# A two-hop graph kernel on one core: the second product's y part behind the packing, and ScalarE's drains one pair later

## The chip, the core and the metric

The kernel runs on one core of a Trainium2 chip. The metric is device time in microseconds. One core has TensorE (PE, matrix products; its weight loads are shown as PEld), VectorE (DVE), ScalarE (ACT), GpSimd (POOL) and SyncE (SP, which here only issues transfers), all reading one on-chip memory; matrix products land in eight PSUM banks. Each engine takes its instructions in the order in which they are written, and waits on semaphores that other engines raise.

## What is computed

`adj` is an 8192 x 8192 matrix of zeros and ones in 32-bit floats (268 MB), `x` is 8192 x 64.

```python
deg = clip(sum(adj, axis=1) + 1, 1)
out = relu(concat([x, (adj @ x + x) / deg]) @ W + b)
y   = layernorm(x + out / max(norm(out), 1e-12))
h   = y
for k in range(2):
    h = tanh(concat([adj @ h, h], axis=1) @ W1[k])
result = layernorm(y + h)
```

So there are three products with the same matrix. The second needs `y`, whose rows come from the first, and the third needs the result of the second.

## The kernel before

The matrix is read from memory once. Rows and columns are cut into 8 x 8 blocks of 1024 x 1024. A row J of blocks is read in the order `ORDERS[J]`; k is the place in that order and I = `ORDERS[J][k]` the column block. The code calls one block a **pair** (g = 8J + k), since it is done in two **steps** (h = 0 and 1, 512 matrix rows each; step number s = 2k + h). A block comes in four **pieces** of 1 MB, two to a step, into a buffer of six slots (`raw`, SLOTS = 6). SP issues the transfer of a piece when DVE has marked it and ACT has counted it six pieces earlier (L318, L319).

Phase 1 (the first 774 us of the profiled execution) does this for each pair:

- DVE `mark` (L826) turns each piece into bytes `marks`; ACT `count` (L369) counts its nonzeros, as a check on the input.
- PE `pack` (L548) packs the marks of one step by 32 small products into `ps_pack`; when both steps are there, DVE saves them (`save_pack`, L833, the CAST) and `expand` (L847, eight instructions) spreads the bits into `planes`, of which two pairs are kept.
- PE `multiply_x` (L598) adds 32 products per step to `accx` (the first product: h = 0 or 1 are its two halves). Where I < J, y of the rows of block I is already known, and `multiply_y` (L622) adds 8 products of 512 columns per step to `accy`, for the second product. Such a pair is called a **lower** pair here. Of row J exactly J pairs are lower: 0 in row 0, 7 in row 7, 28 of 64. In every row from 1 on the last pair (k = 7) is lower.

PE runs one pair behind the packing: after step h of pair g it packs step h of pair g + 1. DVE and ACT thus work on the pieces of pair g + 1 while PE multiplies pair g.

Beside this, the row that has just ended is finished while the next one runs. With `place` = 2k + h in row J, DVE calls `sum_x` for row J - 1 at place 1 (it reads `accx`, banks 0 to 2; bank 0 waits on `product_done` for the first step of the last pair, banks 1 and 2 for the second), then the parts of `finish_one` (normalisation of y) at the places in `FINISH`, and `save_own` at place 15. POOL takes the roots. PE turns y of row J - 1 (`turn_y`, L555, k = 5) and multiplies it with its weights (`weigh_y`, L643 and L646, k = 6, 8 products in row 1 and 16 in the others). ACT drains `accy` of row J - 1 to `agg` (`save_y`, L382) and copies the turned y (`save_y_turn`, L391).

Phase 2 has no reads of the matrix: DVE expands the kept bits again into `ring` (L997) and PE multiplies (L704) the rest of the second and the whole third product. On its way in, PE waits in `check_sums` (L683) for DVE, which first finishes row 7.

The order of work is written out by hand in the program of each engine; no scheduler changes it.

Of the kernel before, what the change touches and what calls it, by code (L numbers as in the profile page):

```python
# [20 lines left out]
NB = N // BLK  # L21
# [5 lines left out]
STEPS = 2 * NB  # L27
# [68 lines left out]
TURN_PAIR = 5  # L96
# [4 lines left out]
def gnn_kernel(nc, x, adj, w0, b0, w1, out):  # L101
# [3 lines left out]
    with ExitStack() as ctx:  # L105
# [54 lines left out]
        mean = sb("mean", [P, TB], F32)  # L160
# [32 lines left out]
        product_done = sem("product_done")  # L193
# [161 lines left out]
        def _(act):  # L355
# [9 lines left out]
            def count(piece):  # L365
                act.wait_ge(raw_landed[piece % SLOTS], 16 * (piece // SLOTS + 1))
                if piece > 1:
                    act.wait_ge(counted, piece - 1)
                act.activation(signs[:, piece % 2, :], raw[:, piece % SLOTS, :].bitcast(U32), ACT.Sign,  # L369
                               accum_out=nonzero[:, piece:piece + 1]).then_inc(counted, 1)  # L370
# [7 lines left out]
            def save_y(J, h):  # L378
                act.wait_ge(product_done, products_until(J, h))
                if J > 1:  # L380
                    act.wait_ge(y_weighed, J)
                act.activation(agg[0][:, h * HALF:(h + 1) * HALF], accy[:, h, :], ACT.Copy,  # L382
                               scale=1.0 / (BIT * Y_SCALE)).then_inc(y_saved, 1)
# [10 lines left out]
            for J in range(NB):  # L394
                for k in range(NB):
                    piece = 4 * (J * NB + k)
                    count(piece)
                    if J > 1 and k == 1:
                        save_y(J - 1, 1)
                    count(piece + 1)  # L400
                    if J == 0 and k == 0:
                        save_x_turn(1)
                    count(piece + 2)
                    if J == 0 and 0 < k < NB - 1:
                        save_x_turn(k + 1)
                    if J > 1 and k == 0:
                        save_y(J - 1, 0)
                    if J > 0 and k == TURN_PAIR + 1:
                        save_y_turn(J - 1)
                    count(piece + 3)  # L410

            def save_sum(m, h):
                act.wait_ge(unit_done, CLOSED[m, h] + 1)
# [122 lines left out]
        def _(pe):  # L536
# [43 lines left out]
            def multiply_x(J, s):  # L580

                k, h = divmod(s, 2)
                I = ORDERS[J][k]
                pe.wait_ge(planes_ready, J * NB + (k + 1))
                if J == 0:
                    pe.wait_ge(x_ready, 2 * k + 2)
                    if s == 0:
                        pe.wait_ge(ones_ready, 1)
                        pe.wait_ge(ident8_ready, 1)
                elif s == 0:  # L590
                    pe.wait_ge(x_saved, BANKS * J)
                pass_wait(pe)
                last = k == NB - 1
                at = 2 * ((J * NB + k) % 2) + h
                for a in range(TB):
                    for q in range(QH):
                        tile = 4 * h + q
                        mm = pe.matmul(row_products(tile), planes[:, at, a, q * P:(q + 1) * P],  # L598
                                       parts[:, I * TB + a, 0:PARTS], start=k == 0 and a == 0 and tile % 3 == 0,
                                       stop=last and I != J and a == TB - 1, skip_group_check=True)  # L600
                if I == J:
                    for q in range(QH):
                        mm = pe.matmul(row_products(4 * h + q), ident8[:, :],
                                       parts[:, J * TB + 4 * h + q, 0:PARTS], start=False, stop=last,
                                       skip_group_check=True)
                return mm

            def multiply_y(J, s):

                k, h = divmod(s, 2)  # L610
                I = ORDERS[J][k]
                begins = I == 0
                ends = all(i >= J for i in ORDERS[J][k + 1:])
                pe.wait_ge(y_ready, I + 1)
                if begins and J == 1:
                    pe.wait_ge(x_ready, 2 * NB)
                elif begins:
                    pe.wait_ge(y_saved, 2 * (J - 2) + (h + 1))
                pass_wait(pe)
                at = 2 * ((J * NB + k) % 2) + h  # L620
                for a in range(TB):
                    mm = pe.matmul(accy[:, h, :], y_pair[:, I * TB + a, :], planes[:, at, a, :], start=begins and a == 0,  # L622
                                   stop=ends and a == TB - 1, skip_group_check=True)
                return mm
# [10 lines left out]
            def weigh_y(J):  # L635

                pe.wait_ge(weights_landed, WEIGHTS)
                pe.wait_ge(y_turn_saved, J + 1)
                if J > 0:
                    pe.wait_ge(y_saved, 2 * J)  # L640
                for tile in range(TB):
                    at = ps_epi[:, tile * D:(tile + 1) * D]
                    mm = pe.matmul(at, featT[:, tile // 2 * P:(tile // 2 + 1) * P], w_y_self[:, tile % 2], start=True,  # L643
                                   stop=J == 0, skip_group_check=True)
                    if J > 0:
                        mm = pe.matmul(at, agg[0][:, tile * P:(tile + 1) * P], w_y[:, :], start=False, stop=True,  # L646
                                       skip_group_check=True)
                mm.then_inc(y_weighed, 1)

            def multiply(J, s):  # L650
                mm = multiply_x(J, s)
                if ORDERS[J][s // 2] < J:
                    mm = multiply_y(J, s)
                mm.then_inc(product_done, 1)

            turn_x(0)
            pack(0, 0)
            weigh_x(0)
# [2 lines left out]
            weigh_x(1)  # L661
            for g in range(PAIRS):
                J, k = divmod(g, NB)
                multiply(J, 2 * k)
                if g + 1 < PAIRS:
                    pack((g + 1) // NB, 2 * ((g + 1) % NB))
                if J == 0 and k < NB - 2:
                    turn_x(k + 2)
                if J > 0 and k == TURN_PAIR:
                    turn_y(J - 1)  # L670
                if J > 0 and k == TURN_PAIR + 1:
                    weigh_y(J - 1)
                multiply(J, 2 * k + 1)
                if g + 1 < PAIRS:
                    pack((g + 1) // NB, 2 * ((g + 1) % NB) + 1)
                if J == 0 and k < NB - 2:
                    weigh_x(k + 2)

            def check_sums():

# [137 lines left out]
        def _(dve):  # L818
# [62 lines left out]
            def finish_one(J, name, half=None):  # L881
# [52 lines left out]
                if name in LINKS:  # L934
# [1 line left out]


            FINISH = {2: ("least", "recip", "scale"), 3: ("own", "square"), 4: ("first",), 6: ("relu",),
                      7: ("resid", "mean"), 8: ("center", "square2"), 9: ("second",), 11: ("norm",),
                      12: ("high", "low")}  # L940

            def save_own(J):

                dve.wait_ge(y_weighed, J + 1)
                if J == NB - 1:
                    dve.wait_ge(ranged, RANGED)
                dve.tensor_copy(own[:, J, :], ps_epi[:, :]).then_inc(own_saved, 1)

            dve.memset(ones[:, :], 1.0).then_inc(checked, 1)
            def beside(g, second):  # L950

                J, k = divmod(g, NB)
                place = 2 * k + second
                if J == 0:
                    if place == 0:
                        dve.wait_ge(consts, 2)
                        dve.tensor_scalar(ident8[:, :].bitcast(U8), ident[:, :], 64.0, None, ALU.mult
                                          ).then_inc(ident8_ready, 1)
                        dve.wait_ge(own_weights_landed, OWN_WEIGHTS)
                    elif place == 1:  # L960
                        split_own(0, 0)
                        split_own(0, 1)
                    else:
                        split_own(k, second)
                    return
                if place == 1:
                    for bank in range(BANKS):
                        sum_x(J - 1, bank)
                for name in FINISH.get(place, ()):
                    finish_one(J - 1, name)  # L970
                if place == STEPS - 1:
                    save_own(J - 1)

            for g in range(PAIRS):
                for second in range(2):
# [142 lines left out]
            expand_units(4)  # L1118
            for bank in range(BANKS):
                sum_x(NB - 1, bank)  # L1120
            for name in STAGES[:6]:
                for half in range(2):
                    finish_one(NB - 1, name, half)
# [143 lines left out]
```

## Time and profile before

| what | value |
|---|---|
| median of 3 runs | 1188.14 us (1186.37 to 1188.22) |
| profiled execution, its own time | 1189.45 us |
| its span, first to last instruction | 1187.7 us |
| PE busy | 973.5 us, 82% |
| DVE busy | 787.2 us, 66% |
| ACT busy | 554.2 us, 47% |
| mean granted TensorE clock | 0.92 of full |
| read from memory | 270.78 MB |
| first multiplication of phase 2 | 774.02 us |

A line of the timeline gives the start in us, the duration in us, engine, line, operation, output and input, how many instructions were merged (x32), and in brackets how long the engine had been idle before and what released it. The ends of matmuls are modelled and overlap the next one's start a little, so intervals between starts are the safer measure. A waits line gives the total, the number of waits and the longest.

### The profile page before, as it was taken

The numbers are of one execution on the slowest core, as the hardware profiler recorded it, in microseconds if no ns is written. First come the engines' busy times: TensorE is split into PE (matmuls) and PEld (weight loads), VectorE is DVE, ScalarE is ACT, GpSimd is POOL, SyncE is SP. The second block draws the span as 40 slices with busy tenths as digits, with TensorE's granted clock in tenths as the row PEclk, the third lists the DMA queues.
The fourth block names the chain that finished last, engine by engine and source line by source line (L and its number), as shares of the span: only waits on it lengthen the run. The fifth ranks groups of instructions, "written<-read, shape, count | busy, mean of one in ns | idle before, by whom it ended". The sixth has DMA issues, their size and how long they took to land. (4 is left out here: it accounts for less than half of the span.)

```text
span 1187.7 us, 27040 instructions
## 1 busy us (share of the span) xinstructions
PE 973.5 (82%) x11154; PEld 714.5 (60%) x11154; DVE 787.2 (66%) x2042; ACT 554.2 (47%) x600; POOL 113.9 (10%) x136
## 2 busy tenths in 40 slices
PE   3876667777778778778788787889999999999996
PEld 3776666676667567667566666636655554444443
DVE  3878887877776866785675766573554546666664
ACT  3877777777766766755865663302100000000000
POOL 1000130120120110130110014020000000000001
PEclk9998889888888898988888988889999999999999
DMA  9999999999998998998989888000000000000000
GB/s 343 382 400 408 408 408 407 407 404 372 396 370 324 400 381 308 373 350 315 361 331 364 301 337 309 9 1 1 1 1 1 1 1 9 10 9 10 10 9 20
DMA packets 87595, 274.65 MB, mean 231 GB/s; under 512 B 21936, under 2 KB 21936, under 8 KB 87472
## 3 DMA queue, kind: packets, MB, share of 16 engines
q1 hardware_dynamic: 84928, 272.27, 60.1%
q8 instruction: 91, 1.49, 0.5%
q10 hardware_dynamic: 2544, 0.62, 0.3%
q14 instruction: 32, 0.26, 0.1%
HBM read 270.78 MB, written 2.10 MB: 230 GB/s over the span
## 5 line engine op out<-in xcount | busy, mean ns | idle before, releaser
L369 ACT ACTIVATE signs<-raw 128x2048 uint8<-128x2048 uint32 x256 | 487.6, 1906 | 120.9 <-DMA raw<-in_adj 120.4
L598 PE MATMUL accx<-parts,planes 128*128 128x129 f16 x4096 | 316.9, 247 | 166.5 <-DVE planes L847 164.9
L598 PEld LDWEIGHTS accx<-parts,planes 128*128 128x128 fp8e4 x4096 | 295.2, 112 | 172.3 <-issue 171.7
L826 DVE TENSOR_SCALAR marks<-raw 128x2048 uint8<-128x2048 f32 x256 | 303.6, 1229 | 35.6 <-DMA raw<-in_adj 26.9
L997 DVE TENSOR_SCALAR ring<-packed 128x256 uint32<-128x256 uint32 (+1 forms) x864 | 174.8, 279 | 66.4 <-PE accx L704 41.5
L704 PE MATMUL accx<-ring,x_pair 128*128 128x512 fp8e4 x640 | 139.6, 379 | 0.0
L548 PEld LDWEIGHTS ps_pack<-pow,marks 128*128 128x128 fp8e4 x4096 | 120.8, 97 | 30.1 <-issue 16.8
L548 PE MATMUL ps_pack<-pow,marks 128*128 128x32 bf16 x4096 | 124.2, 178 | 13.9 <-DVE marks L826 13.6
L833 DVE CAST packed<-ps_pack 128x512 uint16<-128x512 f32 x64 | 44.2, 690 | 126.1 <-PE ps_pack L548 125.5
L847 DVE TENSOR_SCALAR planes<-packed 128x256 uint32<-128x256 uint32 x512 | 116.6, 302 | 7.0 <-DVE packed L833 0.5
L622 PE MATMUL accy<-planes,y_pair 128*128 128x512 fp8e4 x448 | 116.9, 408 | 0.0
L704 PEld LDWEIGHTS accx<-ring,x_pair 128*128 128x128 f16 x640 | 62.7, 98 | 74.1
L704 PE MATMUL accx<-ring,y_pair 128*128 128x512 fp8e4 x416 | 94.9, 384 | 0.0
L704 PE MATMUL accy<-ring,x_pair 128*128 128x512 fp8e4 x384 | 84.2, 379 | 0.0
L622 PEld LDWEIGHTS accy<-planes,y_pair 128*128 128x128 f16 x448 | 45.8, 107 | 47.5 <-issue 14.0
L704 PEld LDWEIGHTS accx<-ring,y_pair 128*128 128x128 f16 x416 | 41.1, 100 | 46.1 <-issue 1.7
L499 POOL TENSOR_SCALAR stat<-stat 128x8 f32<-128x8 f32 (+1 forms) x9 | 15.3, 1698 | 520.5 <-DVE stat L910 520.5
L704 PEld LDWEIGHTS accy<-ring,x_pair 128*128 128x128 f16 x384 | 37.6, 98 | 44.2
L506 POOL TENSOR_SCALAR stat<-stat 128x8 f32<-128x8 f32 (+1 forms) x18 | 3.8, 210 | 539.9 <-DVE stat L1076 359.6
L369 ACT ACTIVATION_READ_ACCUMULATOR signs<-raw 128x1 f32 x256 | 48.1, 188 | 0.0
L424 ACT ACTIVATE agg_more<-accx 128x512 f32<-128x512 f32 x12 | 7.0, 599 | 85.3 <-PE accx L704 82.4
L391 ACT ACTIVATE featT<-ps_epi 128x512 f32<-128x512 f32 x8 | 4.8, 597 | 78.2 <-PE ps_epi L555 78.2
(108 smaller groups left out, 621.6 us busy)
## 6 DMA issues: line engine op xcount, KB each, us to landing
raw<-in_adj SPq DMA_DIRECT2D x256, 1024.0 KB, 9.6
out<-result SPq DMA_DIRECT2D x7, 256.0 KB, 2.6
zpart<-in_x SPq DMA_DIRECT2D x6, 256.0 KB, 12.0
zpart<-in_x ACTq DMA_DIRECT2D x2, 256.0 KB, 11.4
out<-result SPq DMA_DIRECT2D x2, 128.0 KB, 2.0
w_own<-in_L_gnn_W ACTq DMA_DIRECT2D x4, 16.0 KB, 9.7
w_own<-in_L_gnn_W SPq DMA_DIRECT2D x4, 16.0 KB, 9.0
bias<-in_L_gnn_b ACTq DMA_DIRECT2D x1, 32.0 KB, 11.1
```

Of the source, the lines that this page charges most:

```text
L369: act.activation(signs[:, piece % 2, :], raw[:, piece % SLOTS, :].bitcast(U32), ACT.Sign, accum_out=nonzero[:, piece:piece + 1]).then_inc( ...
L391: act.activation(featT[:, :], ps_epi[:, :], ACT.Copy).then_inc(y_turn_saved, 1)
L424: act.activation(agg[m % 2][:, h * HALF:(h + 1) * HALF], acc[m % 3][h], ACT.Copy, scale=1.0 / (BIT * (Y_SCALE if kind == "one" else X2_SCA ...
L499: pool.tensor_scalar(stat[:, cols], stat[:, cols], L2_EPS ** 2, None, ALU.max).then_inc(pool_step, 1)
L548: mm = pe.matmul(ps_pack[:, at:at + NV], marks[:, h, q, a * P:(a + 1) * P], pow2[:, q, :], start=q == 0, stop=q == QH - 1)
L598: mm = pe.matmul(row_products(tile), planes[:, at, a, q * P:(q + 1) * P], parts[:, I * TB + a, 0:PARTS], start=k == 0 and a == 0 and tile ...
L622: mm = pe.matmul(accy[:, h, :], y_pair[:, I * TB + a, :], planes[:, at, a, :], start=begins and a == 0, stop=ends and a == TB - 1, skip_gr ...
L704: mm = pe.matmul(acc[m % 3][h], pair[:, col * TB + a, :], ring[:, u % RING, a, :], start=begins and a == 0, stop=u == CLOSED[m, h] and a = ...
L826: dve.tensor_scalar(out_ap.bitcast(U8), raw[:, piece % SLOTS, :], 1.0, 64.0, ALU.is_equal, ALU.mult).then_inc(marked, 1)
L833: dve.tensor_copy(packed[:, at:at + 2 * TB * NW].bitcast(U16), ps_pack[:, :]).then_inc(pack_saved, 1)
L847: ins = dve.tensor_scalar(bits[:, :, bit * NW // 4:(bit + 1) * NW // 4], words, shift, 0x40404040, op, ALU.bitwise_and)
L997: ins = dve.tensor_scalar(bits[:, :, bit * NW // 4:(bit + 1) * NW // 4], words, shift, 0x40404040, op, ALU.bitwise_and)
```

## The change

Four things are moved; no work is added or taken away.

1. PE, in a lower pair: the y part of the second step stands behind the packing of the next pair's second step, not ahead of it. `product_done` of that step is raised after the y part.
2. PE: `weigh_y` goes from the middle of pair k = 6 to the end of pair k = 7.
3. ACT: `save_y` of half 0 goes from k = 0 to k = 1, that of half 1 from near the start of k = 1 to its end, and `save_y_turn` from k = 6 to k = 7.
4. DVE: `save_own` of row J - 1 goes from place 15 of row J to place 5 of row J + 1; that of row 6 now stands in phase 2, ahead of the finishing of row 7. `square2` goes from place 8 to 9, `high` from 12 to 11.

```diff
                     count(piece)
-                    if J > 1 and k == 1:
-                        save_y(J - 1, 1)
                     count(piece + 1)
...
-                    if J > 1 and k == 0:
+                    if J > 1 and k == 1:
                         save_y(J - 1, 0)
-                    if J > 0 and k == TURN_PAIR + 1:
+                    if J > 0 and k == TURN_PAIR + 2:
                         save_y_turn(J - 1)
                     count(piece + 3)
+                    if J > 1 and k == 1:
+                        save_y(J - 1, 1)
...
-                multiply(J, 2 * k)
+                lower = ORDERS[J][k] < J
+                mm = multiply_x(J, 2 * k)
+                if lower:
+                    mm = multiply_y(J, 2 * k)
+                mm.then_inc(product_done, 1)
...
-                if J > 0 and k == TURN_PAIR + 1:
-                    weigh_y(J - 1)
-                multiply(J, 2 * k + 1)
+                mm = multiply_x(J, 2 * k + 1)
+                if not lower:
+                    mm.then_inc(product_done, 1)
                 if g + 1 < PAIRS:
                     pack((g + 1) // NB, 2 * ((g + 1) % NB) + 1)
+                if lower:
+                    multiply_y(J, 2 * k + 1).then_inc(product_done, 1)
...
+                if J > 0 and k == NB - 1:
+                    weigh_y(J - 1)
...
-                      7: ("resid", "mean"), 8: ("center", "square2"), 9: ("second",), 11: ("norm",),
-                      12: ("high", "low")}
+                      7: ("resid", "mean"), 8: ("center",), 9: ("square2", "second"), 11: ("norm", "high"),
+                      12: ("low",)}
...
-                if place == STEPS - 1:
-                    save_own(J - 1)
+                if place == 5 and J > 1:
+                    save_own(J - 2)
...
                 sum_x(NB - 1, bank)
+            save_own(NB - 2)
```

PE in row 7, pairs k = 1 and 2 (both lower). L598 is the x part of a step, L622 its y part, L548 the packing for the next pair. Before:

```order
L598 MATMUL accx<-parts,planes 128x129 x32
L622 MATMUL accy<-planes,y_pair 128x512 x8
L548 MATMUL ps_pack<-pow,marks 128x32 x32
L598 MATMUL accx<-parts,planes 128x129 x32
L622 MATMUL accy<-planes,y_pair 128x512 x8
L548 MATMUL ps_pack<-pow,marks 128x32 x32
L598 MATMUL accx<-parts,planes 128x129 x32
```

The same place in the changed kernel:

```order
L598 MATMUL accx<-parts,planes 128x129 x32
L622 MATMUL accy<-planes,y_pair 128x512 x8
L548 MATMUL ps_pack<-pow,marks 128x32 x32
L598 MATMUL accx<-parts,planes 128x129 x32
L548 MATMUL ps_pack<-pow,marks 128x32 x32
L622 MATMUL accy<-planes,y_pair 128x512 x8
L598 MATMUL accx<-parts,planes 128x129 x32
```

In the second step the packing has gone ahead of the y part; the first step is as it was.

PE at the end of phase 1, the pair k = 7 of row 7, which packs nothing. L643 and L646 are `weigh_y`, L704 (before) is the first unit of phase 2. Before:

```order
L598 MATMUL accx<-parts,planes 128x129 x32
L622 MATMUL accy<-planes,y_pair 128x512 x8
L598 MATMUL accx<-parts,planes 128x129 x32
L622 MATMUL accy<-planes,y_pair 128x512 x8
L704 MATMUL accx<-ring,y_pair 128x512 x40
```

In the changed kernel, where the unit's line is L706 and the last rows stand for 16 products of `weigh_y`:

```order
L598 MATMUL accx<-parts,planes 128x129 x32
L622 MATMUL accy<-planes,y_pair 128x512 x8
L598 MATMUL accx<-parts,planes 128x129 x32
L622 MATMUL accy<-planes,y_pair 128x512 x8
L643 MATMUL ps_epi<-w_own,featT 128x64
L646 MATMUL ps_epi<-w_y,agg 128x64
```

`weigh_y` of row 6 now stands between the last y part and phase 2; in the other rows it stands between the last pair of a row and the first of the next.

## Rows read from the trace of the kernel before

**Rows 1.** Windows: span, busy us (count) of PE, PEld, DVE, ACT, POOL; clock, DMA, GB/s.

```profile
90.00:240.00 150.00, 104.12 (x1870) 97.70 (x1869) 122.80 (x235) 116.98 (x119) 19.65 (x17) 0.86 1.03 408
240.00:750.00 510.00, 390.37 (x6011) 334.52 (x6012) 354.08 (x663) 339.61 (x355) 65.70 (x68) 0.88 0.91 347
```

**Rows 2.** Waits of SP's queue, 240 to 750 us: who waits for whom, total, times, longest.

```profile
SPq L318 <- DVE marks L826: 396.2, 166, 13.0
```

**Rows 3.** Waits of the engines, 240 to 750 us.

```profile
PE accx L598 <- DVE planes L847: 122.2, 43, 4.3
DVE packed L833 <- PE ps_pack L548: 108.0, 33, 5.6
...
ACT agg L382 <- PE accy L622: 46.9, 5, 11.8
ACT featT L391 <- PE ps_epi L555: 45.6, 6, 12.0
```

**Rows 4.** Timeline of PE, row 7, the lower pair k = 1.

```profile
680.75 3.60 PE L598 MATMUL accx<-parts,planes 128*128 128x129 f16 x32 [2.69 <-DVE planes L847]
684.14 1.94 PE L622 MATMUL accy<-planes,y_pair 128*128 128x512 fp8e4 x8
...
686.71 1.99 PE L598 MATMUL accx<-parts,planes 128*128 128x129 f16 x32
688.53 1.89 PE L622 MATMUL accy<-planes,y_pair 128*128 128x512 fp8e4 x8
690.26 0.95 PE L548 MATMUL ps_pack<-pow,marks 128*128 128x32 bf16 x32
693.90 3.16 PE L598 MATMUL accx<-parts,planes 128*128 128x129 f16 x32 [2.69 <-DVE planes L847]
```

**Rows 5.** Timeline of DVE over the end of that pair.

```profile
691.25 0.69 DVE L833 CAST packed<-ps_pack 128x512 uint16<-128x512 f32 x1 [5.52 <-PE ps_pack L548]
692.05 1.71 DVE L847 TENSOR_SCALAR planes<-packed 128x256 uint32<-128x256 uint32 x8
693.67 2.36 DVE L826 TENSOR_SCALAR marks<-raw 128x2048 uint8<-128x2048 f32 x2
```

**Rows 6.** Timeline of PE in row 0: two x parts, behind a short and a longer wait.

```profile
91.91 1.99 PE L598 MATMUL accx<-parts,planes 128*128 128x129 f16 x32 [0.81 <-DVE planes L847]
...
103.04 3.62 PE L598 MATMUL accx<-parts,planes 128*128 128x129 f16 x32 [2.69 <-DVE planes L847]
```

**Rows 7.** Timeline of PE in row 6: turn_y, then the first product and the end of weigh_y.

```profile
634.45 0.64 PE L555 MATMUL ps_epi<-ident,zpart 128*128 128x128 f32 x4
...
648.13 0.41 PE L643 MATMUL ps_epi<-w_own,featT 128*128 128x64 f32 x2
...
651.73 1.99 PE L598 MATMUL accx<-parts,planes 128*128 128x129 f16 x32
```

**Rows 8.** Timeline of DVE where row 6 ends: sum_x of banks 1 and 2, then the cast.

```profile
667.02 0.16 DVE L872 COPY degree<-accx 128x3 f32<-128x3 f32 x1 [3.17 <-PE accy L622]
...
667.96 0.68 DVE L833 CAST packed<-ps_pack 128x512 uint16<-128x512 f32 x1
```

**Rows 9.** Timeline of DVE: the casts of the first pair of row 2 and the last of row 7.

```profile
196.76 0.68 DVE L833 CAST packed<-ps_pack 128x512 uint16<-128x512 f32 x1
...
762.62 0.69 DVE L833 CAST packed<-ps_pack 128x512 uint16<-128x512 f32 x1 [3.65 <-PE ps_pack L548]
```

**Rows 10.** Timeline of POOL and DVE in row 7, k = 4.

```profile
715.37 1.04 POOL L489 TENSOR_TENSOR own<-parts 128x512 f32<-128x512 f16 x1
...
718.43 3.10 DVE L847 TENSOR_SCALAR planes<-packed 128x256 uint32<-128x256 uint32 x8
```

**Rows 11.** Timeline of PE and DVE over the change of phase.

```profile
774.02 8.80 PE L704 MATMUL accx<-ring,y_pair 128*128 128x512 fp8e4 x40
787.47 0.19 PE L683 MATMUL ps_pack<-counts,ones 128*1 128x1 f32 x2 [4.66 <-DVEq L1020]
...
775.16 0.29 DVE L898 TENSOR_SCALAR rdeg<-degree 128x4 f32<-128x4 f32 x2
```

More of the change, by code:

```diff
@@ L648, in weigh_y @@
                 mm.then_inc(y_weighed, 1)
[L650 to L654, printed above, removed]
             turn_x(0)
```

## Prediction

> **What bounds the kernel now.** I read the speed of the reads first, since the matrix must come in once. From 90 to 240 us the transfers run at 408 GB/s, from 240 to 750 us at 347 [rows 1]. So phase 1 is bound by its reads in rows 0 and 1, and by something else later. SP's own waits name it: 396 us in which a slot was not free because DVE had not marked it [rows 2]. The waits of the engines then show a ring [rows 3]: DVE stands 108 us before the cast, for PE's packing, and PE stands 122 us before the x part, for DVE's expansion. Neither engine is full; each waits for the other once per pair.
>
> One turn of the ring, in a lower pair, is 13.15 us from x part to x part (680.75 to 693.90) [rows 4]. The reader is to see three things in it. PE does x, y, packing, x, y, packing, and only then can DVE cast (691.25) and expand, so that PE stands 2.69 us [rows 4, 5]. The y part just ahead of the packing takes 1.73 us (688.53 to 690.26), and DVE needs nothing of it. And the first x part takes 3.39 us to the next start where the second takes 1.82: it runs at the lower of TensorE's two clock levels, 1.57 us more, behind the 2.69 us of idleness [rows 4].
>
> A block is 4 x 1.049 MB, at 408 GB/s 10.28 us. Lower pairs are slower than the reads by 2.9 us.
>
> **The ruler.** From the cast of the first pair of row 2 to that of the last pair of row 7 are 762.62 - 196.76 = 565.9 us for 47 pairs [rows 9]. 26 of them are lower; at 13.15 us they make 341.9. `weigh_y` takes 651.73 - 648.13 = 3.60 us on PE [rows 7], in six of them 21.6. That leaves 202.4 us for 21 other pairs, 9.64 each, their drains, POOL's disturbances and copies included.
>
> **The change, part by part.**
>
> *The y part behind the packing.* Now x, y, packing, x, packing stand ahead of the cast, and the y part of 1.73 us fills PE's wait of 2.69. The turn loses 1.73 us; the bubble left is 0.96. A bubble of that size did not bring the clock down: in row 0 an x part behind 0.81 us took 1.99, one behind 2.69 us took 3.62 [rows 6]. So a lower pair that follows a lower pair should also lose the 1.57 us: 13.15 - 1.73 - 1.57 = 9.85 us. One that follows a pair that is not lower still stands behind a full bubble, and I keep 1.57 us there. By `ORDERS` these are 15 of the 26 (2, 3, 4, 3, 2 and 1 in rows 2 to 7). Lower pairs: 26 x 9.85 = 256.1, and 15 x 1.57 = 23.6.
>
> The cover must hold. DVE's own turn is cast to marks 2.42 us and four marks of 1.18 (2.36 for two) [rows 5], 7.1 us, and up to 2.5 of row work: 9.6 at most, under 9.85. DVE's marks of the second step are ready 4.7 us and one row operation (taken like the cast, which has as many elements, 0.69) after the expansion; PE comes to that packing after x, y, packing and x, about 6.2. Where `square2` and `high` have been moved they keep this true.
>
> *The end of a row.* `product_done` of the second step now comes after the y part, and `sum_x` waits for it. There the y part is not hidden: y, then 667.96 - 667.02 = 0.94 us of sums [rows 8], then the cast. Such a turn takes 9.85 + 1.73 + 0.94 = 12.5 us, five times 2.67 more: 13.4.
>
> *weigh_y.* Its 3.60 us were on the ring in pair k = 6. Now they stand after the last y part, where PE would stand for the sums, the cast and the expansion, 0.94 + 2.65 = 3.59 us. They fit exactly, for nothing; uncovered they would cost five times 3.6. In the sum the 21.6 vanish.
>
> *ACT.* Its waits of 46.9 and 45.6 us [rows 3] go, as each drain stands where PE has passed a pair ago. They were not the ring's end except through SP, so I count nothing for them. Moved back, the drain of half 1 is awaited by the first y part of block 0 at k = 1 in rows 4 to 7. ACT ends it one count and one drain after the last piece lands; PE comes there after mark 1.2, packing 0.95, cast to x part 2.65 and 6.2 of its own work, 11 us. Covered.
>
> *save_own.* The five inside phase 1 wait for a `weigh_y` of a pair earlier; nothing. The one in phase 2 does wait: PE does `weigh_y` of row 6 for 3.6 us after its last y part, DVE's sums are done 0.94 after it, so DVE stands 2.66 and copies 0.69 before it can finish row 7. PE in turn waits for that finishing already (4.66 us at 787.47) [rows 11]; its own units are pushed back by 3.6 too, and the wait stays. DVE's stage at 775.16 moves back relative to the last y part, by 3.3 us, and all of phase 2 with it.
>
> *POOL.* While it reads its squares, DVE's eight expansions took 3.10 us against 1.71 [rows 5, 10]. This is untouched and lies inside the 9.64 and in two lower pairs, 2.8 us. `turn_y`, 0.64 us [rows 7], stays in five lower pairs, 3.2 us at most. The ruler counts both already.
>
> **The sum.** 202.4 + 256.1 + 23.6 + 13.4 = 495.5 us in place of 565.9. At the reads' own pace 47 x 10.28 = 483.2, so PE and DVE still set the end, by 12. The last cast comes at 196.8 + 495.5 = 692.3. Then 2.65 to the x part (693.90 - 691.25), two steps without packing at full clock, each 690.26 - 686.71 = 3.55 [rows 4], 7.1, 3.3 for `save_own`, and phase 2 as it was, 1187.7 - 774.02 = 413.7. That is a span of 1119.1. The profiled execution took 1.75 more than its span, and lies 1.3 above the median: 1119.5 us.
>
> **The rivals.**
>
> *A, the reads take over.* Pairs that are not lower also begin behind a shorter bubble when they follow a lower one (8 times, up to 1.57 each), so the ring may fall below 10.28. Then the last cast is at 196.8 + 483.2 = 680.0, 12.3 earlier: 1107. For it: the sum is only 12 above. Against: a fast pair cannot give back more than six slots hold.
>
> *B, the clock stays low.* If 0.96 us of idleness is enough to lose it in every lower pair, the other 11 and the last pair cost 12 x 1.57 = 18.8: 1138. Rows 6 speak against, with x parts alone. The Trainium skill, in "TensorE: Matmul & The Clock Gate" on HAM oscillation, says that a kernel whose bursts of products are parted by waits can go cold at every one of them; by that rule it would be this 1138, and here the 0.81 us row disagrees.
>
> *C, slower: the reads give no more late in the kernel.* If 347 GB/s [rows 1] were what the memory gives from 240 us on, a pair would cost 12.09 us whatever PE does; 47 make 568, nothing is won, and the 3.3 us of phase 2 are paid: 1191.4. It decides from the point where no stretch behind 240 us can pass 350 GB/s. Against it stand SP's 396 us of waiting for DVE.
> "DMA: Bandwidth & Descriptors" of the Trainium skill, where it explains its 436 GB/s, says that transfers from memory are held to about 358 GB/s per core; by that an estimate would be 11.7 us per pair and 1174 us, and the 408 of this trace speaks against it.
>
> *D, a wait takes the place.* If `sum_x` behind the later `product_done` or the ACT drains held DVE, the row ends would cost 3.6 more each, 18: 1137.
>
> **Chances.** The forecast with its surroundings 0.60, A 0.22, B 0.07, D 0.07, C 0.04. The range reaches from below A (phase 1 entirely at the reads' pace, and some clock won back in phase 2) to B: 1105 to 1138. Faster by over 0.2% 0.96, within 0.2%, about what a measurement of this kernel can tell from none, 0.02, slower 0.02.
>
> **What would show it.** In the profile after: windows from 240 us on near 390 to 400 GB/s; PE's wait for `planes` near 1 us in lower pairs, with x parts of 2.0 us behind it; intervals near 10 us in row 7; ACT's waits for `accy` and `ps_epi` gone; the first unit of phase 2 near 706 us and a wait of about 4 us in `check_sums`. Wrong would be: x parts of 3.4 us in all lower pairs, a long wait of DVE on `accx` at row ends, or 350 GB/s with SP still waiting for DVE.

## The result

The changed kernel takes 1120.7 us (median of 4 runs, 1119.6 to 1121.8) against 1188.2 us, a ratio of 0.9433 with a 95% interval of 0.9417 to 0.9450. A second measurement, beside the last experiments, gave 1120.1 us and 0.9431 (0.9410 to 0.9451). The forecast was 1119.5 us, which is 68.6 us less than before; 67.5 came.

From the page of the profiled execution: its span, and by fortieths of it the clock and the speed of the transfers:

```profile
span 1119.7 us, 27040 instructions
...
PEclk9998888888989998999899999999999999999998
...
GB/s 341 387 392 408 408 408 407 403 407 408 389 408 408 400 404 408 382 399 408 389 385 406 392 392 183 1 1 1 1 1 1 1 11 9 11 6 5 10 10 21
```

The windows view, columns as in [rows 1]:

```profile
240.00:670.00 430.00, 351.30 (x5767) 295.06 (x5765) 341.00 (x633) 333.08 (x343) 67.64 (x62) 0.92 1.01 399
```

The reads now run at 399 GB/s from 240 us on, where they had 347 up to 750 us [rows 1] and 356 in the same stretch, 240 to 670 us; the mean clock there went from 0.88 to 0.92. The waits view from 240 to 690 us, which answers to [rows 3], and then that of SP's queue:

```profile
PE accx L598 <- DVE planes L849: 72.2, 37, 3.6
DVE packed L835 <- PE ps_pack L548: 56.3, 29, 4.3
...
DVE marks L828 <- DMA raw<-in_adj: 6.9, 8, 2.5
ACT agg L382 <- PE ps_epi L646: 4.6, 3, 2.4
```

```profile
SPq L318 <- DVE marks L828: 359.0, 165, 9.8
SPq L319 <- ACT signs L369: 11.1, 23, 0.7
```

PE's wait for `planes` fell from 122 to 72 us, DVE's for the packing from 108 to 56 (over a stretch 60 us shorter, in which nearly the same pairs are done), and ScalarE's two waits of 46 us are all but gone. The lower pair k = 6 of row 6, which answers to [rows 4], on PE:

```profile
601.17 1.99 PE L598 MATMUL accx<-parts,planes 128*128 128x129 f16 x32 [0.95 <-DVE planes L849]
603.00 1.89 PE L622 MATMUL accy<-planes,y_pair 128*128 128x512 fp8e4 x8
604.72 0.95 PE L548 MATMUL ps_pack<-pow,marks 128*128 128x32 bf16 x32
605.52 1.98 PE L598 MATMUL accx<-parts,planes 128*128 128x129 f16 x32
607.35 0.96 PE L548 MATMUL ps_pack<-pow,marks 128*128 128x32 bf16 x32
608.15 1.89 PE L622 MATMUL accy<-planes,y_pair 128*128 128x512 fp8e4 x8
610.99 1.98 PE L598 MATMUL accx<-parts,planes 128*128 128x129 f16 x32 [0.95 <-DVE planes L849]
```

From x part to x part it is 9.82 us, against the 13.15 of the pair in [rows 4]. The y part stands behind the packing, the bubble is 0.95 us, and the x part behind it takes 1.82 us to the next start, at full clock. At the end of row 6, PE and then DVE:

```profile
617.96 1.89 PE L622 MATMUL accy<-planes,y_pair 128*128 128x512 fp8e4 x8
619.69 0.33 PE L643 MATMUL ps_epi<-w_own,featT 128*128 128x64 f32 x2
...
623.46 1.98 PE L598 MATMUL accx<-parts,planes 128*128 128x129 f16 x32
```

```profile
619.89 0.16 DVE L874 COPY degree<-accx 128x3 f32<-128x3 f32 x1 [3.97 <-PE accy L622]
...
620.83 0.68 DVE L835 CAST packed<-ps_pack 128x512 uint16<-128x512 f32 x1
```

`weigh_y` (from 619.69; the next x part starts at 623.46) fills what would have been the wait. DVE waits for the y part before the sums, and the cast comes 0.94 us behind them, as in [rows 8]. The change of phase, which answers to [rows 11], on PE and DVE:

```profile
702.55 0.33 PE L643 MATMUL ps_epi<-w_own,featT 128*128 128x64 f32 x2
...
706.07 8.80 PE L706 MATMUL accx<-ring,y_pair 128*128 128x512 fp8e4 x40
719.19 0.19 PE L685 MATMUL ps_pack<-counts,ones 128*1 128x1 f32 x2 [4.32 <-DVEq L1022]
```

```profile
706.27 0.69 DVE L949 COPY own<-ps_epi 128x512 f32<-128x512 f32 x1 [2.50 <-PE ps_epi L646]
```

The casts that bound the 47 pairs, as in [rows 9]:

```profile
197.29 0.68 DVE L835 CAST packed<-ps_pack 128x512 uint16<-128x512 f32 x1
...
692.81 0.69 DVE L835 CAST packed<-ps_pack 128x512 uint16<-128x512 f32 x1 [2.77 <-PE ps_pack L548]
```

495.5 us in place of 565.9. By kind of pair, from the starts of the 64 casts in each timeline (a pair's time is from its cast to the next; "behind a lower" says what the pair before it was):

| kind | count | before, us | after, us | mean after |
|---|---|---|---|---|
| lower, behind a lower | 10 | 138.1 | 100.7 | 10.07 |
| lower, behind another | 11 | 144.4 | 124.5 | 11.32 |
| lower, last of a row | 5 | 64.9 | 69.6 | 13.92 |
| not lower | 21 | 218.5 | 200.6 | 9.55 |
| together | 47 | 565.9 | 495.5 | |

The last kind lost 17.9 us; 14.4 of it are the four `weigh_y` that stood in such pairs before. The other two of the six stood in lower pairs behind a lower one.

### The profile page after: what moved, and what is told of

The parts are those of the page before. It is cut to its first block and busy times, and to the rows that moved or that the text cites. A ratio compares the mean times of both kernels' runs of the same rounds, so it can differ in the third digit from the quotient of the medians.

```text
span 1119.7 us, 27040 instructions
## 1 busy us (share of the span) xinstructions
PE 945.7 (84%) x11154; PEld 683.3 (61%) x11154; DVE 788.9 (70%) x2042; ACT 560.6 (50%) x600; POOL 120.9 (11%) x136
## 5 line engine op out<-in xcount | busy, mean ns | idle before, releaser
L369 ACT ACTIVATE signs<-raw 128x2048 uint8<-128x2048 uint32 x256 | 488.8, 1910 | 140.6 <-DMA raw<-in_adj 139.9
L598 PE MATMUL accx<-parts,planes 128*128 128x129 f16 x4096 | 290.7, 236 | 115.8 <-DVE planes L849 114.7
L598 PEld LDWEIGHTS accx<-parts,planes 128*128 128x128 fp8e4 x4096 | 270.3, 106 | 129.7 <-issue 129.3
L548 PE MATMUL ps_pack<-pow,marks 128*128 128x32 bf16 x4096 | 123.8, 177 | 24.7 <-DVE marks L828 23.6
L548 PEld LDWEIGHTS ps_pack<-pow,marks 128*128 128x128 fp8e4 x4096 | 117.9, 96 | 38.3 <-issue 31.7
L706 PE MATMUL accx<-ring,x_pair 128*128 128x512 fp8e4 x640 | 139.6, 379 | 0.0
L622 PE MATMUL accy<-planes,y_pair 128*128 128x512 fp8e4 x448 | 112.6, 396 | 0.0
L706 PEld LDWEIGHTS accx<-ring,x_pair 128*128 128x128 f16 x640 | 62.7, 98 | 74.1
L706 PE MATMUL accx<-ring,y_pair 128*128 128x512 fp8e4 x416 | 94.8, 384 | 0.0
L706 PE MATMUL accy<-ring,x_pair 128*128 128x512 fp8e4 x384 | 84.2, 379 | 0.0
L622 PEld LDWEIGHTS accy<-planes,y_pair 128*128 128x128 f16 x448 | 43.0, 103 | 44.7 <-issue 8.9
L706 PEld LDWEIGHTS accx<-ring,y_pair 128*128 128x128 f16 x416 | 41.1, 100 | 45.9 <-issue 1.7
L706 PEld LDWEIGHTS accy<-ring,x_pair 128*128 128x128 f16 x384 | 37.6, 98 | 44.2
L424 ACT ACTIVATE agg<-accx 128x512 f32<-128x512 f32 x10 | 5.9, 597 | 70.2 <-PE accx L706 63.8
## 6 DMA issues: line engine op xcount, KB each, us to landing
bias<-in_L_gnn_b ACTq DMA_DIRECT2D x1, 32.0 KB, 11.1
```

What stands on the lines that cost most here:

```text
L424: act.activation(agg[m % 2][:, h * HALF:(h + 1) * HALF], acc[m % 3][h], ACT.Copy, scale=1.0 / (BIT * (Y_SCALE if kind == "one" else X2_SCA ...
L548: mm = pe.matmul(ps_pack[:, at:at + NV], marks[:, h, q, a * P:(a + 1) * P], pow2[:, q, :], start=q == 0, stop=q == QH - 1)
L706: mm = pe.matmul(acc[m % 3][h], pair[:, col * TB + a, :], ring[:, u % RING, a, :], start=begins and a == 0, stop=u == CLOSED[m, h] and a = ...
```

## The experiments

All but experiment 9 keep the whole computation. Each time is a median on the device, each ratio is to the kernel before, run on the same chip. The kernel before had a median of 1190.3 us beside experiments 1 to 4, 1190.2 beside 5 to 8, 1188.4 beside 9 to 11, and 1188.2 beside the changed kernel. So a difference of medians to the changed kernel can be off by some 2 us; where that matters the difference by the ratios is given too.

**1. The y part alone.** On the kernel before, the PE loop of the changed one but for this:

```diff
+                if J > 0 and k == TURN_PAIR + 1:
+                    weigh_y(J - 1)
                 mm = multiply_x(J, 2 * k + 1)
...
-                if J > 0 and k == NB - 1:
-                    weigh_y(J - 1)
```

> The kernel before, with the y part of the second step behind the packing and nothing else moved (weigh_y in pair k = 6, ScalarE's drains and save_own where they were). Theory (the ring of PE and DVE sets phase 1, each part has its own price): the changed kernel's 1120.7, plus 21.6 us for six weigh_y on the ring, minus 3.3 us for save_own in phase 2: 1139, and up to 7.9 more if the uncovered wait of 3.6 us at five row ends brings the clock down behind it: 1139 to 1147. Rival (ScalarE's drains in their old places hold the transfers now that the ring is faster): 1155 or more, with SP waiting on the counting for tens of us.

1145.2 us, ratio 0.9624 (0.9608 to 0.9640). This one move brings 45 of the 68 us. The 47 pairs take 519.3 us; the two lower pairs that still hold a `weigh_y` take 13.42, which is 9.82 + 3.60. The theory's range held (1139 to 1147) and the rival's 1155 did not come, though ScalarE still stood 36 us before `accy`; a smaller price of its lateness is not excluded by this run (experiment 4).

**2. The drains alone.** On the kernel before:

```diff
-                    if J > 1 and k == 1:
-                        save_y(J - 1, 1)
...
-                    if J > 1 and k == 0:
+                    if J > 1 and k == 1:
                         save_y(J - 1, 0)
...
                     count(piece + 3)
+                    if J > 1 and k == 1:
+                        save_y(J - 1, 1)
```

> The kernel before, with only ScalarE's two drains of accy moved back to pair k = 1. Theory: ScalarE's 46.9 us of waiting were off the ring: 1188, within 2. Rival (the drains held the counting, and so the slots): 10 to 20 us faster.

1189.4 us, ratio 0.9997 (0.9983 to 1.0011): nothing, as expected. ScalarE's 46.9 us of waiting cost nothing in the old order. The copy of the turned y was not moved here.

**3. The drains back.** On the changed kernel, all three of ScalarE's moves undone.

```diff
+                    if J > 1 and k == 1:
+                        save_y(J - 1, 1)
                     count(piece + 1)
...
-                    if J > 1 and k == 1:
+                    if J > 1 and k == 0:
                         save_y(J - 1, 0)
-                    if J > 0 and k == TURN_PAIR + 2:
+                    if J > 0 and k == TURN_PAIR + 1:
                         save_y_turn(J - 1)
                     count(piece + 3)
-                    if J > 1 and k == 1:
-                        save_y(J - 1, 1)
```

> The changed kernel, with ScalarE's drains and the copy of the turned y back in their old places. Theory (counted at nothing in the prediction): 1121, within 2. Rival (with weigh_y at the end of the row the drain of half 0 waits until PE has ended it, some 10 us, and the six slots run full): 3 us or more per row end, 1135 to 1150, with SP's waits on L319 well above 11 us.

1128.4 us, ratio 0.9478 (0.9460 to 0.9496): 7.7 us more than the changed kernel by the medians and 5.4 by the ratios. That lies between the two expectations, and the interval just clears the changed kernel's 0.9417 to 0.9450. The waits of the engines, and then those of SP's queue, 240 to 690 us:

```profile
ACT agg L382 <- PE ps_epi L646: 50.5, 5, 10.7
...
DVE marks L828 <- DMA raw<-in_adj: 33.2, 36, 2.3
```

```profile
SPq L318 <- DVE marks L828: 221.8, 125, 6.7
SPq L319 <- ACT signs L369: 152.2, 93, 11.4
```

In the changed kernel SP waits 11.1 us on L319, and here 152. SP's two waits together hardly differ, 370 and 374 us, and the profile puts each wait down to the one of the two that ended last; so what has changed is that the last is now often the counting. The drain of half 0 stands for up to 10.7 us behind `weigh_y`; meanwhile nothing is counted, no slot comes free, and 33 us of waiting for data appear at DVE, which had 6.9. So moving the two drains of `accy` is worth nothing in the old order (experiment 2), while all three moves together are worth 5 to 8 us in the new one.

**4. weigh_y back.** On the changed kernel, `weigh_y` and the copy it needs again in pair k = 6 (the diff of experiment 1, and `TURN_PAIR + 1` in ScalarE's loop).

> The changed kernel, with weigh_y (and the copy it needs) back in pair k = 6. Theory: six weigh_y of 3.6 us come back onto the ring, phase 2 wins 3.3: 1139, and up to 1147 if the clock falls behind the open wait of 3.6 us at row ends. Rival (weigh_y hides in slack of the reads wherever it stands): 1121 or less.

1139.5 us, ratio 0.9578 (0.9554 to 0.9603), 18.8 us more by the medians and 17.3 by the ratios. The step of `weigh_y` in row 6, on PE:

```profile
612.10 1.98 PE L598 MATMUL accx<-parts,planes 128*128 128x129 f16 x32 [0.95 <-DVE planes L849]
616.46 0.41 PE L643 MATMUL ps_epi<-w_own,featT 128*128 128x64 f32 x2
...
620.06 1.99 PE L598 MATMUL accx<-parts,planes 128*128 128x129 f16 x32
...
625.52 1.98 PE L598 MATMUL accx<-parts,planes 128*128 128x129 f16 x32 [0.95 <-DVE planes L849]
```

That pair is 13.42 us where the changed kernel has 9.82. This kernel has the same order on PE as experiment 1 and is 5.7 us faster, on the same chip. The two differ in the places of the two drains of `accy` and in DVE's moves (`save_own`, `square2`, `high`). Which of these brings the 5.7 us was not tried apart.

**5. save_own later.** On the changed kernel, in phase 2:

```diff
-            save_own(NB - 2)
             for name in STAGES[:6]:
...
                 for name in STAGES[12:]:
                     finish_one(NB - 1, name, half)
+            save_own(NB - 2)
```

> The changed kernel, with the save_own of row 6 in phase 2 behind the finishing of row 7. Theory (DVE's 2.5 us of waiting and its copy of 0.7 push the finishing, for which PE waits 4.32 us): PE waits about 1.1 us there, 1117.5. Rival (weigh_y itself, 3.6 us ahead of the first unit, sets phase 2): 1120.7.

1116.7 us, ratio 0.9382 (0.9369 to 0.9395). PE at the change of phase:

```profile
701.88 8.80 PE L706 MATMUL accx<-ring,y_pair 128*128 128x512 fp8e4 x40
711.82 0.19 PE L685 MATMUL ps_pack<-counts,ones 128*1 128x1 f32 x2 [1.15 <-DVEq L1022]
```

From the first unit to `check_sums` are 9.94 us against 13.12, and the wait is 1.15 us. These 3.18 us, of the 4 that the kernel is faster by the medians (6 by the ratios), are the price of `save_own` where the change put it.

**6. The bubble filled.** On the changed kernel, behind the second packing of each pair of rows 1 to 7 that is not lower, 8 products into a bank that phase 1 does not use:

```diff
+            def fill(J, s):
...
+                for a in range(TB):
+                    mm = pe.matmul(accx[:, 3, :], parts[:, I * TB + a, 0:P], planes[:, at, a, :], start=a == 0,
+                                   stop=a == TB - 1, skip_group_check=True)
...
-                if not lower:
+                if not lower and J == 0:
                     mm.then_inc(product_done, 1)
...
+                if J > 0 and not lower:
+                    fill(J, 2 * k + 1).then_inc(product_done, 1)
```

> The changed kernel, with 8 products of 512 columns, whose results nobody reads, behind the second packing of each pair of rows 1 to 7 that is not lower: the bubble there shrinks from 2.69 to 0.96 us, and nothing on the ring gets longer. Theory (the 1.57 us in a lower pair behind such a pair are TensorE's clock, lost in the bubble): the 15 such pairs go from 11.4 to 9.85 us, 23.6 us less, of which the reads allow about 12 in phase 1: 1107 to 1110. Rival (the first x part of these pairs is slow for another reason, its data or DVE beside it): 1120.7.

1113.7 us, ratio 0.9357 (0.9344 to 0.9370). It does more work and is 7 us faster by the medians, 9 by the ratios; 1107 to 1110 were expected. Row 5, a pair that is not lower and the x part of the lower pair behind it (L632 is the filler):

```profile
486.05 1.89 PE L632 MATMUL accx<-planes,parts 128*128 128x512 fp8e4 x8
488.98 1.98 PE L598 MATMUL accx<-parts,planes 128*128 128x129 f16 x32 [1.04 <-DVE planes L861]
490.80 1.89 PE L622 MATMUL accy<-planes,y_pair 128*128 128x512 fp8e4 x8
```

The x part takes 1.82 us to the next start, as it does in all 15 lower pairs that follow another kind. The 11 lower pairs behind others fall from a mean of 11.32 to 10.22 us, six of them to 9.8 to 10.0, and the mean granted clock rises from 0.943 to 0.977. The 47 pairs take 489.3 us, not 495.5 less 23.6: the pairs that are not lower grew where the data had not landed. DVE's wait for it rose from 6.9 to 48.2 us (waits view, 240 to 690 us):

```profile
DVE marks L840 <- DMA raw<-in_adj: 48.2, 50, 2.3
```

**7. The sums no longer wait for y.** On the changed kernel, `product_done` of the second step at the x part, a new semaphore for the y part.

```diff
-                mm = multiply_x(J, 2 * k + 1)
-                if not lower:
-                    mm.then_inc(product_done, 1)
+                multiply_x(J, 2 * k + 1).then_inc(product_done, 1)
...
-                    multiply_y(J, 2 * k + 1).then_inc(product_done, 1)
+                    multiply_y(J, 2 * k + 1).then_inc(y_added, 1)
...
                     dve.wait_ge(product_done, 2 * g - 2)
+                    if lower_until(g - 1):
+                        dve.wait_ge(y_added, lower_until(g - 1))
```

> The changed kernel, with product_done of the second step raised after the x part, and a semaphore of its own for the y part (for the drains and for planes). sum_x no longer waits for y: the cast at a row end comes 2.67 us earlier, but PE then still has y and weigh_y, 5.3 us, before the next x part. Theory (at the row end PE with weigh_y is the bound behind the sums): the turn falls from 12.5 (14.1) by 2.7 us and the next pair grows by about 2: 3 to 4 us in all, 1117. Rival (the whole 13.4 us of the row ends come from sum_x waiting for y): 1107 to 1110.

1116.0 us, ratio 0.9373 (0.9360 to 0.9386). DVE at the end of row 6:

```profile
614.93 0.16 DVE L882 COPY degree<-accx 128x3 f32<-128x3 f32 x1 [1.44 <-PE accx L606]
...
615.87 0.68 DVE L841 CAST packed<-ps_pack 128x512 uint16<-128x512 f32 x1
...
626.68 0.69 DVE L841 CAST packed<-ps_pack 128x512 uint16<-128x512 f32 x1 [1.38 <-PE ps_pack L556]
```

The last pair of row 6 falls from 12.49 to 10.00 us, and the first of row 7 grows from 9.32 to 10.81 (626.68 - 615.87): 1.0 us won, not 2.5, since PE still has y and `weigh_y` to do. The time is near the theory's 1117 and outside the rival's 1107 to 1110.

**8. weigh_y later still.** On kernel 7, with the phase 2 edit of experiment 5 and:

```diff
-                if J > 0 and k == NB - 1:
-                    weigh_y(J - 1)
+                if J > 1 and k == 0:
+                    weigh_y(J - 2)
...
                 if u == 4:
+                    weigh_y(NB - 2)
                     check_sums()
```

and both drains of `accy` at the end of pair k = 1.

> As the kernel with the early x signal, and weigh_y one pair later still (in the bubble behind the first pair of the next row, that of row 6 ahead of check_sums in phase 2), both drains of accy at the end of pair k = 1, and the save_own of row 6 behind the finishing of row 7. Theory: row ends fall to 9.85 us (5 x 2.67), weigh_y fills a bubble of 2.69 and keeps the clock, PE's wait in check_sums hides the last: the reads become the bound, 1104 to 1109. Rival (ScalarE's drains, now waiting for weigh_y, hold the counting): 1112 or more, with waits on L319 of 50 us.

1108.7 us (1105.9 to 1111.0), ratio 0.9321 (0.9307 to 0.9335): within the 1104 to 1109 expected, 12 us less than the changed kernel, and the lowest median found, though its interval overlaps that of experiment 10. SP's wait for the counting (its line is L324 here) rose from 11.1 to 79.8 us, so the rival's mechanism is there too, but did not decide. The pairs take 489.0 us.

**9. What the reads allow.** On the changed kernel, without the y part of the second product in phase 1.

```diff
-                if lower:
-                    mm = multiply_y(J, 2 * k)
...
-                if lower:
-                    multiply_y(J, 2 * k + 1).then_inc(product_done, 1)
```

> The changed kernel without the y part of the second product in phase 1 (this part of the computation is left out), so that every pair costs PE and DVE less than the reads (about 9.6 us). It shows what the reads alone allow for the 47 pairs. Theory (rival A's floor, 10.28 us a pair at 408 GB/s): 483 us, 1108. Rival (the reads never hold 408 GB/s over a long stretch; the two filled and shortened kernels stopped at 489): 489 to 491 us, 10.4 a pair, 1114.

1110.4 us, ratio 0.9344 (0.9322 to 0.9367), 488.8 us for the 47 pairs, 10.40 each. The windows view, columns as in [rows 1]:

```profile
240.00:670.00 430.00, 305.12 (x5512) 296.77 (x5510) 347.48 (x648) 338.62 (x347) 77.44 (x70) 0.83 1.02 406
```

With PE's load down and the clock at 0.83, the reads give 406 GB/s, and DVE waits 57.5 us for data. So the rival's 489 to 491 us and 10.4 a pair came, and the theory's floor of 483 did not; the time, 1110.4, lies between their 1108 and 1114.

**10. Both.** Kernel 8 with the filler of experiment 6 in the bubbles that hold no `weigh_y`.

> The kernel with weigh_y one pair later still, plus the 8 unread products in each bubble of rows 1 to 7 that has no weigh_y in it. Theory (phase 1 is at the reads' floor already): the clock rises, the time does not, 1106 to 1110. Rival (the kernel with later weigh_y still loses time to the low clock in 10 pairs): 1100 to 1104.

1110.4 us, ratio 0.9340 (0.9319 to 0.9362). The clock is 0.975 against 0.951 of kernel 8, the pairs take 491.4 us, and nothing is won. The rival's 1100 to 1104 did not come; phase 1 stands at the reads, as the theory had it, with its 1110 just passed.

**11. The changed kernel again.**

> The changed kernel once more, on the same chip as the kernel that combines both edits: 1120.7, within 3.

1120.1 us, as expected; 493.7 us for the pairs, against 495.5 in the first profile. So two profiles of one kernel differ by some 2 us there.

## Why the prediction held, and where it did not

*The bound.* The ring of PE and DVE, with the reads behind it, is what experiments 1, 6 and 9 show: shorten the ring and the reads speed up, up to 406 GB/s, with nothing done to the transfers. Rival C (the reads give no more late in the kernel) is refuted by the row of experiment 9, and already by the 399 GB/s of the changed kernel. With it goes the estimate of 1174 us from the 358 GB/s per core of "DMA: Bandwidth & Descriptors" of the Trainium skill; the measurement decides, and it says 399 GB/s in the changed kernel.

*The y part.* 9.85 us were forecast for a lower pair behind a lower one, 9.82 came in seven of ten, and the other three carry a turn of y (10.3) or POOL's reading (11.45). For one behind another pair 11.42 were forecast and 11.4 is the commonest. The mechanism of the clock was argued ahead from two rows; experiment 6 shows it, since the x part loses its slowness when unread work fills the bubble. The price is not paid every time: in the kernel before, 5 of the 26 lower pairs had an x part of 1.82 us behind the same 2.69 us, in the changed one 2 of the 15 behind a full bubble, so 15 times 1.57 is somewhat too much. Rival B did not occur: in the changed kernel a bubble of 0.95 us left the clock up every time. The cold start at every burst that "TensorE: Matmul & The Clock Gate" of the Trainium skill describes under HAM oscillation, for longer waits than these, is seen in the changed kernel in 13 of the 15 lower pairs behind a bubble of 2.7 to 2.8 us, and behind none of 0.95.

*The end of a row.* Forecast 12.5 us, or 14.1 behind another pair; measured 12.49 and a mean of 14.28. By rival D it would have been 3.6 us more each; that did not occur. Experiment 7 shows that most of the extra time is not the semaphore's fault (1.0 of 2.5 us won in row 6): PE's own y part and `weigh_y` follow.

*weigh_y.* Forecast 21.6 us from the ring; putting it back cost 17 to 19 us, 3.6 per pair where the reads left nothing to hide it. Part of the difference is that putting it back ends the wait for `save_own` in phase 2: from the end of the last y part to `check_sums` are 735.59 - 721.53 = 14.06 us there and 719.19 - 702.55 = 16.64 in the changed kernel, 2.6 less. Experiment 4 over the change of phase:

```profile
721.53 8.80 PE L706 MATMUL accx<-ring,y_pair 128*128 128x512 fp8e4 x40
735.59 0.19 PE L685 MATMUL ps_pack<-counts,ones 128*1 128x1 f32 x2 [5.26 <-DVEq L1022]
```

*save_own.* 3.3 us forecast, 3.18 in experiment 5.

*ACT, the step that failed.* "They were not the ring's end except through SP, so I count nothing for them." For the drains of `accy` in the old order that is right (experiment 2, 0.9997). In the new order it is not: without ScalarE's moves the kernel is 5 to 8 us slower (experiment 3), since the drain then waits for `weigh_y` and the counting behind it stops SP. The path through SP, which the sentence names and puts at nothing, is the one that costs.

*Rival A and its floor, mis-sized.* 10.28 us per pair came from the best 150 us of the trace. Over a long stretch the reads give 10.40 (experiment 9), so the measured floor for 47 pairs is 489 and not 483 us. The forecast lay 12 us above the floor that I gave and 6.7 above the measured one; the lower end of the range, 1105, could not have been reached by phase 1 alone. The pairs in which A saw more to win, not lower and behind a lower one in the same row, are nine and not eight. They took 83.1 us, against 86.8 before without their `weigh_y`: 3.7 us won of up to 14.

*Errors that cancelled.* The 26 lower pairs took 294.8 us against 293.1 forecast, the others 200.6 against 202.4. That their sum met the 495.5 is luck: two profiles of the same kernel differ by 2 us there. One move at a time, the 47 pairs tell more. The y part took them from 565.9 to 519.3 us (experiment 1), 46.6 where the prediction's terms give 48.8. What lies between experiments 1 and 4, the drains and DVE's moves, took 6.7 more (512.7), where the prediction has nothing; that some of it is `save_own` is not excluded. `weigh_y` took the last 17.1, where it has 21.6. So two terms were too large by 2.2 and 4.5 us, and a term put at nothing made up for them. Each of these figures is good to some 2 us, so the first is hardly an error, and the other two are.

## What to carry to other kernels

When two engines wait for each other once per turn, look for work of the waited-for engine that stands ahead of its hand-over though the other does not need it, and put it behind. Count what the closed bubble does to TensorE's clock too: here it gave nearly as much in most lower pairs behind a lower one (1.57 us) as the hidden work (1.73 us). A queue that waits harmlessly in a slow ring can hold a faster one, so each such wait is to be priced again against the new period; and a floor is to be taken from a run in which nothing else is late.

## What the runs showed that was not expected

Unread products made the kernel faster: 8 more per bubble saved 7 us in experiment 6, by keeping the granted clock at 0.977 in place of 0.943. Where the reads were already the bound (experiment 10) they saved nothing. And the reads had a ceiling that no reordering tried here passed: the four kernels that came nearest (experiments 6, 8, 9, 10) took 489.3, 489.0, 488.8 and 491.4 us for the same 47 blocks, 10.4 to 10.5 us for 4.19 MB.
